# Moving the low-rank weight preparation and the bias rows of an 8-core transformer kernel ahead of its last blocks

## The chip, the cores and the metric

The kernel runs on the 8 cores of one Trainium2 chip. The time is that of the slowest core, in microseconds (us). Cores 0 to 3 sit on one die, 4 to 7 on the other. A core has five engines with queues of their own: PE (TensorE, matrix products; PEld are its weight loads), DVE (VectorE), ACT (ScalarE), POOL (GpSimd) and SP, which here only issues DMAs. They wait for each other by semaphores. PE writes its products into eight PSUM banks.

## The reference

The input has 4 sequences of 1024 tokens with 128 features. Two stages follow each other, each as x + layernorm(stage(layernorm(x))).

```python
for l in range(6):                                    # stage 1
    q, k, v = x @ Wq + bq, x @ Wk + bk, x @ Wv + bv   # 16 heads of 8
    Qp, Kp = favor_phi(q), favor_phi(k)               # exp(u - |x|^2/2), exp(-u - |x|^2/2)
    a = causal_linear_attention(Qp, Kp, v)            # in chunks of 128, with a running state
    h1 = layer_norm(x + a @ Wo + bo)
    x = layer_norm(h1 + relu(h1 @ W1 + bf1) @ W2 + bf2)
for blk in range(3):                                  # stage 2, two low-rank linears a block
    y = gelu(layernorm(qlora_linear(h, 2 * blk)))
    h = h + qlora_linear(y, 2 * blk + 1)
# qlora_linear(x, i): x @ ((q/7.5 - 1) * scale + lora_b @ lora_a).T + bias, D = 128, rank 32
```

## The kernel before

Each core computes 512 tokens of one sequence. Tokens are handled in blocks of 256 (two chunks of 128). For each of the 6 layers there are four tasks, 24 in all: the first two blocks of a sequence give the running state that the core's own last two need. Tasks -1 to 18 run in a software pipeline (`ITERATIONS`, `STEADY`); the last eight tasks, called L0 to L3 (layer 5 of 6), P0, P1 (last layer, keys and values alone, for the state) and O0, O1 (last layer, the core's own blocks), are finished by an order written out by hand in `end()`, one for each engine. Each engine executes its list strictly in order, with semaphore waits in it. `END` lists the same steps once more, in the order in which PE fills the banks, with the bank of each: a step that writes a bank first waits (`claim`, `released`) until the step that held it before has been read.

The steps of a task are, with their names in `END`: `QP`, `KP` (query and key projections, each as two products of a high part in `project` and one of a low part in `project_low`, which waits for POOL's `x_lo`), `LQK` (`logits`), `VP` (`values`), `KT` (`keys_by_token`), `KV` (`key_values`), `SC0`, `SC1` (`scores`), `AVM` (`attend_chunks`, `attend_state`), `T`, `AT`, `WO` (`attention_by_token`, `attention_by_feature`, `out_projection`), `HT` (`h1_by_feature`), `W1a`, `W1b` (`first_product`, `first_product_low`), `W2` (`second_product`), `XD` (`x_by_feature`). Layer normalisations go DVE (sum, statistics), POOL (power -1/2), DVE (normalise).

Stage 2 starts when O0 and O1 have come out of stage 1. For both blocks p = 0, 1 and k = 0, 1, 2 it goes: `lora_first` or `lora_folded` on PE, `hidden_statistics` on DVE, power on POOL, `hidden` on DVE, `normed_feat` on PE, `gelu` on ACT. The chain of a block starts with DVE's `output_gain`, `output_bias`, `output_statistics`, `centred_output`, `input_sum`, `input_statistics` and `first_h`, and PE's `h_feat` takes the result of `first_h`. Bank 4p+i of block p holds, for i = 0, the running sum and h; for i = 1, 3, the first products; for i = 2 the normed transposes. The biases are put into the banks ahead of the products by `add_row`, a product of the identity with a bias row.

The weights of stage 2 are prepared on the chip: DVE's `dequantise` and `scale_weights`; PE's `lora_b_by_rank` turns six rank-32 matrices; `second_weight_rows` builds two matrices by rows; `lora_weights(1)` two and `lora_weights(0)` four matrices, each matrix one product of 128 and one of 32 rows; `folded_weights` multiplies two pairs; ACT copies each result out of its bank. Before the change all this stands on PE behind the attention of O1, partly between the pieces of the two feed-forwards, and `banks_free(0)`, `banks_free(1)` let the bias rows of a block start only when all of its four banks are free and the folded weights are copied:

```python
for bank in range(4 * p, 4 * p + 4):
    released(pe, bank, HELD_LAST[bank])
pe.wait_ge(wm_ready, 1)
```

## Time and profile before

| | |
|---|---|
| Median of 3 runs | 347.11 us (346.73 to 347.42) |
| The profiled execution's own time | 348.92 us |
| Its span, slowest core (3) | 347.2 us |
| PE busy | 322.9 us (93%) |
| DVE, ACT, POOL busy | 249.4, 217.1, 157.8 us |

The span runs from a core's first instruction to its last; the execution's own time has 1.72 us around it. The profile is of the slowest core. A matmul of 4-byte floats is recorded as two instructions, so x10 in a row of `add_row` means five bias rows.

### The profile page before, as it was taken

The page shows a single profiled execution, that of the slowest core. Times are in us where ns is not written, and L with a number is a line of the kernel's source. Part 1 is how long each engine was busy: PE and PEld are TensorE (multiplying, and loading weights), DVE is VectorE, ACT ScalarE, POOL GpSimd, SP SyncE. Part 2 cuts the span into 40 slices and gives each one's busy share as a digit, 9 for nine tenths or more (in the row PEclk, how much of TensorE's full clock was granted, in tenths as well). Part 3 has the DMA queues.
Part 4 walks back from the last instruction along what each step waited for, and adds up shares of the span by engine and source line. Part 5 has one row for each costly group of instructions (what it writes and reads, how often), then busy time and mean ns, then how long its engine had stood idle before and what let it go on. Part 6 is the DMA issues. An engine that isn't in the chain of part 4 may idle for free.

```text
span 347.2 us, 15251 instructions; the slowest of 8 cores (344.0 to 347.2 us)
## 1 busy us (share of the span) xinstructions
PE 322.9 (93%) x6411; PEld 270.6 (78%) x6411; DVE 249.4 (72%) x565; ACT 217.1 (63%) x463; POOL 157.8 (45%) x237
## 2 busy tenths in 40 slices
PE   7788999999999999999999999999999978898993
PEld 7666888888887888887888887888787855686683
DVE  6658678778777777885887886787796476748265
ACT  3545876776885777785687677668657673462141
POOL 4602546543754462573454475247457620253132
PEclk9999999999999999999999999999999998998799
DMA  7102200120101022001022001106000000000000
GB/s 166 52 17 79 65 5 2 34 62 24 44 4 34 2 64 65 3 2 34 4 63 64 3 3 34 34 33 171 13 4 2 3 2 2 4 2 0 1 3 30
DMA packets 4535, 10.67 MB, mean 31 GB/s; under 512 B 652, under 2 KB 2004, under 8 KB 4468
## 3 DMA queue, kind: packets, MB, share of 16 engines
q1 hardware_dynamic: 3936, 9.33, 9.3%
q8 instruction: 52, 0.85, 1.0%
q10 hardware_dynamic: 532, 0.37, 0.5%
q14 instruction: 15, 0.12, 0.1%
HBM read 9.44 MB, written 0.26 MB: 28 GB/s over the span
## 4 chain that ended last, share of the span: by engine, by line
PE 84%; issue 5%; DVE 4%; POOL 3%; ACT 3%; POOLq 0%; DVEq 0%; ACTq 0%
PE banks L512 11%; PE banks L661 11%; PE banks L483 10%; PE banks L583 7%; PE banks L598 7%; PE banks L641 6%; PE banks L591 6%; PE banks L532 4%; PE banks L648 3%; PE banks L607 3%; PE banks L616 3%; PE banks L560 2%; PE banks L548 2%; PE banks L805 2%; PE banks L565 1%
## 5 line engine op out<-in xcount | busy, mean ns | idle before, releaser
L1368 DVE TENSOR_TENSOR scores_masked<-banks,causal 128x1024 f32<-128x1024 f32 x88 | 103.6, 1220 | 25.1 <-PE banks L483 23.2
L1764 POOL TENSOR_TENSOR ln_rstd<-ln_var_eps,minus_half 128x2 f32<-128x2 f32 x22 | 15.4, 700 | 80.5 <-DVE ln_var_eps L1388 80.4
L512 PE MATMUL banks<-scores_masked,v_padded 128*32 128x128 f32 x1408 | 45.5, 274 | 3.5 <-issue 3.5
L483 PE MATMUL banks<-phi_q_by_parity,phi_k 32*64 32x128 f32 (+1 forms) x1408 | 42.2, 338 | 2.7 <-ACT phi_q L1054 1.1
L661 PE MATMUL banks<-w_ffn,ff_feat 128*128 128x128 f32 x352 | 43.9, 276 | 0.0
L512 PEld LDWEIGHTS banks<-scores_masked,v_padded 128*32 128x32 f32 x1408 | 38.3, 110 | 5.3 <-issue 5.1
L661 PEld LDWEIGHTS banks<-w_ffn,ff_feat 128*128 128x128 f32 x352 | 41.4, 191 | 0.8 <-ACT ff_feat L1119 0.4
L1119 ACT ACTIVATE ff_feat<-banks,tables_by_feature 128x256 f32<-128x256 f32 x88 | 36.8, 478 | 7.3 <-PE banks L648 5.8
L1037 ACT ACTIVATE lines_squares<-banks,b_qk 128x256 f32<-128x256 f32 x92 | 36.2, 476 | 6.8 <-PE banks L565 6.8
L483 PEld LDWEIGHTS banks<-phi_q_by_parity,phi_k 32*64 32x64 f32 x1408 | 28.1, 133 | 13.4 <-issue 3.9
L1054 ACT ACTIVATE phi_q<-banks 128x512 f32<-128x512 f32 x22 | 13.2, 598 | 37.6 <-PE banks L583 37.6
L1768 POOL TENSOR_TENSOR ln_rstd<-ln_var_eps,minus_half 128x2 f32<-128x2 f32 x22 | 15.4, 699 | 33.6 <-DVE ln_var_eps L1396 33.6
L1047 ACT ACTIVATE phi_q_by_parity<-banks,other_head_bias 128x512 f32<-128x512 f32 x44 | 30.1, 692 | 0.3 <-PE banks L583 0.3
L641 PE MATMUL banks<-h_feat_hi,w_hi 128*128 128x256 f32 x88 | 26.1, 321 | 0.0
L1787 POOL TENSOR_TENSOR x_feat_lo<-x_feat,x_feat_hi 128x256 fp32r<-128x256 f32 x24 | 17.7, 738 | 16.0 <-ACT x_feat L1091 14.4
L1792 POOL TENSOR_TENSOR h_feat_lo<-h_feat,h_feat_hi 128x256 fp32r<-128x256 f32 x22 | 16.5, 749 | 18.7 <-ACT h_feat L1103 18.7
L1080 ACT ACTIVATE attn_num_den<-banks,den_eps 128x512 f32<-128x512 f32 x22 | 15.1, 687 | 14.3 <-PE banks L532 13.2
L1415 DVE TENSOR_SCALAR x_normed_cur<-ln_in,ln_stats,ln_rstd 128x128 f32<-128x128 f32 x40 | 13.9, 389 | 13.9 <-POOL ln_rstd L1768 13.7
L1440 DVE SCALAR_TENSOR_TENSOR state<-banks,head_parity,state 128x32 f32<-128x32 f32 x84 | 17.2, 246 | 7.9 <-PE banks L548 5.7
L641 PE MATMUL banks<-h_feat_hi,w_lo 128*128 128x256 f32 x88 | 22.6, 280 | 0.0
L583 PE MATMUL banks<-lines_squares,w_lines 32*64 32x256 f32 x368 | 17.1, 410 | 3.8 <-ACT lines_squares L1037 1.4
L1087 ACT ACTIVATE attn_feat<-banks 128x256 f32<-128x256 f32 x22 | 8.5, 386 | 18.2 <-PE banks L598 18.0
(155 smaller groups left out, 741.3 us busy)
## 6 DMA issues: line engine op xcount, KB each, us to landing
w_ffn<-packed_w_ffn SPq DMA_DIRECT2D x6, 512.0 KB, 4.0
layer_rows<-packed_layer_rows SPq DMA_DIRECT2D x5, 512.0 KB, 3.7
w_attn<-packed_w_attn SPq DMA_DIRECT2D x5, 256.0 KB, 2.7
x_in_tok<-x SPq DMA_DIRECT2D x4, 128.0 KB, 5.3
q_int<-packed_q_int SPq DMA_DIRECT2D x1, 384.0 KB, 5.2
q_bias_rows<-packed_q_bias SPq DMA_DIRECT2D x1, 384.0 KB, 8.2
layer_rows<-packed_layer_rows SPq DMA_DIRECT2D x1, 320.0 KB, 6.5
out<-x_tok SPq DMA_DIRECT2D x2, 128.0 KB, 1.7
```

What stands on the lines that cost most here:

```text
L483: return nc.tensor.matmul(P[where, g, CH * at:CH * at + CH * (halves.stop - halves.start)], k, q.rearrange("p h a i -> p (h a i)"), start= ...
L512: ins = nc.tensor.matmul(attn_bank(f)[to:to + 32, CH * s:CH * s + CH], VP[:, buf, s, 8 * f + 2 * g + par, :], SM[:, f, g, 1 - s, :, par, : ...
L583: ins = nc.tensor.matmul(logit_banks(t, keys)[to:to + 64, f, :], w.rearrange("p h c -> p (h c)"), QS[rg, t % 2, keys, what, :], start=(wha ...
L591: ins = nc.tensor.matmul(chunks(step, t)[:, s, :], feats[:, CH * s:CH * s + CH], w, start=True, stop=True)
L598: ins = nc.tensor.transpose(chunks(step, t)[:, s, :], tok[:, s, :], IDN[:, :])
L641: nc.tensor.matmul(half(step, t, i), w[:, l % 2, 128 * f:128 * f + 128], HFH[:, buf, :], start=(i == 0 and n == 0), stop=False, skip_group ...
L661: ins = nc.tensor.matmul(chunks("W2", t)[:, s, :], Y[:, t % 2, f, CH * s:CH * s + CH], WD[:, l, f, :], start=(first and s == 0 and f == ti ...
L1037: ins = nc.scalar.activation(QS[:, t % 2, n, what, :], half(step, t), function, bias=BQK[:, LAYERS * n + l:LAYERS * n + l + 1], scale=S_X)
L1047: return nc.scalar.activation(QE[:, t % 2, :, par, :].rearrange("p (f q) i -> p f q i", f=2), logit_banks(t, False).rearrange("p f (q i) - ...
L1119: ins = nc.scalar.activation(Y[:, t % 2, f, :], half(step, t, i), ACT.Relu, bias=column("bf1", t // NBLK * FT + f))
L1368: nc.vector.tensor_tensor(SM[:, f, 2 * pair:2 * pair + 2].rearrange("p g s h a i -> p g s (h a i)"), by_chunk_, MASK[:, :, :, :, :].rearra ...
L1787: nc.gpsimd.tensor_tensor(XL[:, t % 2, :], XT[:, t % NBLK, :], XH[:, t % 2, :].bitcast(F32), ALU.subtract).then_inc(xl_ready, 1)
```

## The change

- The preparation of the stage-2 weights gets steps of its own in `END` (`RANK`, `WROWS`, `WEFF0`, `WEFF1`, `WEFF2`, `WFOLD`), with banks claimed and emptied as for any other step. `lora_b_by_rank` turns three matrices at a time (two transposes in place of six; ACT copies three pieces of 32 rows in place of two). It stands between P1's key projection and `h1_by_feature(L3)`, `second_weight_rows` ahead of O0's projections, and `lora_weights`, now in three pieces of two matrices, among O0's projections and ahead of `logits(O0)`. `folded_weights` comes behind the first product of stage 2. DVE's `dequantise` and `scale_weights` move ahead accordingly.
- `banks_free` becomes `bank_free`, for one bank. The first bias row stands ahead of `attention_by_token(O1)`, two among the feed-forwards of O0 and O1, three between the last `second_product` and `h_feat(0)`, and two behind `h_feat(0)`.
- The orders of all four engines in `end()` are rewritten; on ACT `gelu_table` moves from behind `attn_copy(O0)` to behind `next_h(0, 0)`; on DVE `first_h(0)` moves ahead of `output_bias(1)`; on POOL `weights_1_lo(5)` comes first, and `x_tokens(L0)`, `x_tokens(L1)`, whose results nothing reads, are left out. O1's logits keep banks 4 to 7; their step moves ahead of `scores(O0, 1)` as before, but now ahead of `keys_by_token(O0)`, and O1's projections ahead of `values(O0)`.

The diff, cut to its core (eight columns of indentation are taken off):

```diff
+       ("W1b", L3, (4,)), ("VP", P1, (7,)), ("W1a", L3, (5,)), ("LQK", P1, (2, 3)), ("W2", L3, (4,)), 
+       ("XD", L2, (7,)), ("WROWS", O1, (1,)), ("QP", O0, (4,)), ("KP", O0, (6,)), ("WEFF1", O1, (7,)), 
+       ("WEFF0", O1, (1,)), ("XD", L3, (7,)), ("WEFF2", O1, (0,)), ("KT", P1, (6,)), ("LQK", O0, (0, 1, 2, 3)), 
+       ("QP", O1, (4,)), ("KP", O1, (6,)), ("VP", O0, (7,)), ("KV", P1, (7,)), ("SC0", O0, (0, 1, 2, 3)), 
...
+def wanted(t):
+
+    return t < 0 or full_task(t + NBLK)
+
+
+def wanted_to(t):
+
+    return sum(wanted(u) for u in range(-NBLK, t + 1))
 
...
+def pair_of_rows(step, n=128):
+
...
         def lora_b_by_rank():
+            claim(pe, "RANK", O1)
             pe.wait_ge(q_in, 48)
-            pe.wait_ge(scores_masked, 4 * nth(O1) - 1)
-            for w in range(NW):
-                ins = nc.tensor.transpose(rank_bank(w), LB[:, w, :], IDN[:, :])
-            ins.then_inc(lb_full, 1)
-
-        def lora_weights(n):
-
-            if n == 0:
-                pe.wait_ge(wr_ready, 1)
+            for n in range(2):
+                ins = nc.tensor.transpose(pair_of_rows("RANK", 32 * QBLK)[:, D * n:D * n + D],
+                                          LB[:, QBLK * n:QBLK * n + QBLK, :].rearrange("p w r -> p (w r)"), IDN[:, :])
+            fill("RANK", O1, ins)
+
+        def lora_weights(k):
...
+            claim(pe, step, O1)
             pe.wait_ge(dq_step, 2)
-            pe.wait_ge(lb_ready, 1)
-            for w in range(4) if n == 0 else range(4, NW):
-                nc.tensor.matmul(weight_bank(w), QW[:, w, :], IDN[:, :], start=True, stop=False)
-                ins = nc.tensor.matmul(weight_bank(w), LA[:, w, :], LBT[:, w, :], start=False, stop=True)
-            ins.then_inc(we_full[n], 1)
+            emptied(pe, "RANK", O1)
+            for i in range(2):
+                w, to = 2 * k + i, pair_of_rows(step)[:, D * i:D * i + D]
+                nc.tensor.matmul(to, QW[:, w, :], IDN[:, :], start=True, stop=False)
+                ins = nc.tensor.matmul(to, LA[:, w, :], by_rank(w), start=False, stop=True)
+            fill(step, O1, ins)
 
         def second_weight_rows():
-
+            claim(pe, "WROWS", O1)
             pe.wait_ge(dq_step, 2)
-            pe.wait_ge(lb_ready, 1)
+            emptied(pe, "RANK", O1)
             for k in range(QBLK - 1):
-                w, bank = 2 * k + 1, P[:, WEIGHT_ROWS_BANK, D * k:D * k + D]
-                nc.tensor.matmul(bank, IDN[:, :], QW[:, w, :], start=True, stop=False)
-                ins = nc.tensor.matmul(bank, LBT[:, w, :], LA[:, w, :], start=False, stop=True)
-            ins.then_inc(wr_full, 1)
...
-            pe.wait_ge(wr_ready, 1)
-            for n in range(2):
-                pe.wait_ge(we_ready[n], 1)
+            claim(pe, "WFOLD", O1)
+            emptied(pe, "WROWS", O1)
+            emptied(pe, "WEFF1", O1)
+            emptied(pe, "WEFF2", O1)
             for k in range(QBLK - 1):
-                ins = nc.tensor.matmul(P[:, FOLDED_BANK, D * k:D * k + D], WR[:, k, :], WE[:, 2 * k + 2, :],
+                ins = nc.tensor.matmul(pair_of_rows("WFOLD")[:, D * k:D * k + D], WR[:, k, :], WE[:, 2 * k + 2, :],
                                        start=True, stop=True)
-            ins.then_inc(wm_full, 1)
-
-        def banks_free(p):
-
-            for bank in range(4 * p, 4 * p + 4):
-                released(pe, bank, HELD_LAST[bank])
-            pe.wait_ge(wm_ready, 1)
-            pe.wait_ge(qb_in, 16)
-            pe.wait_ge(qbs_ready, 1)
+            fill("WFOLD", O1, ins)
+
+        def bank_free(p, bank):
+
+            released(pe, 4 * p + bank, HELD_LAST[4 * p + bank])
 
         def h_feat(p):
 
...
@@ -811,6 +817,8 @@
             pe.wait_ge(hf_ready[p], k + 1)
             for s in range(CPT):
                 chunk = slice(CH * s, CH * s + CH)
+                if s == 0:
+                    emptied(pe, f"WEFF{k}", O1)
                 ins = nc.tensor.matmul(q_half(L_1[k], p)[:, chunk], HF[:, k % 2, p, chunk], WE[:, 2 * k, :],
                                        start=False, stop=(k == 0), skip_group_check=True)
             if k == 0:
@@ -819,6 +827,7 @@
         def lora_folded(k, p):
 
             pe.wait_ge(gelu_done[p], k + 1)
+            emptied(pe, "WFOLD", O1)
             for s in range(CPT):
...
-            second_product(L2, "W1b", (2, 3))
+            lora_b_by_rank()
             h1_by_feature(L3)
...
+            second_weight_rows()
             project(O0, "QP", 0)
             project(O0, "KP", D)
+            project_low(O0, "QP", 0)
+            lora_weights(1)
             project_low(O0, "KP", D)
-            project_low(O0, "QP", 0)
...
+            lora_weights(0)
             x_by_feature(L3)
+            lora_weights(2)
+            keys_by_token(P1)
             logits(O0)
+            project(O1, "QP", 0)
+            project(O1, "KP", D)
+            project_low(O1, "QP", 0)
+            project_low(O1, "KP", D)
             values(O0)
...
             key_values(O1)
             attend_chunks(O1, (1,))
             attend_state(O1)
-            lora_b_by_rank()
+            bank_free(0, 3)
+            add_row(L_1[1], QB[:, 2, :], 0)
...
-            second_weight_rows()
             first_product_low(O0, "W1a", (0, 1))
+            bank_free(0, 0)
+            add_row(SUM, QBS[:, :], 0)
             second_product(O0, "W1b", (2, 3))
             h1_by_feature(O1)
             second_product(O0, "W1a", (0, 1))
+            first_product(O1, "W1a", (0, 1))
...
+            bank_free(0, 1)
+            add_row(L_1[0], QB[:, 0, :], 0)
             second_product(O1, "W1b", (2, 3))
             second_product(O1, "W1a", (0, 1))
-            lora_weights(0)
+            add_row(L_1[2], QB[:, 4, :], 0)
+            bank_free(1, 1)
+            add_row(L_1[0], QB[:, 0, :], 1)
+            bank_free(1, 3)
+            add_row(L_1[1], QB[:, 2, :], 1)
+            h_feat(0)
+            add_row(L_1[2], QB[:, 4, :], 1)
+            lora_first(0, 0)
+            bank_free(1, 0)
+            add_row(SUM, QBS[:, :], 1)
             folded_weights()
-            banks_free(0)
-            add_row(L_1[1], QB[:, 2, :], 0)
-            add_row(SUM, QBS[:, :], 0)
-            banks_free(1)
-            add_row(SUM, QBS[:, :], 1)
-            add_row(L_1[0], QB[:, 0, :], 1)
-            add_row(L_1[0], QB[:, 0, :], 0)
-            h_feat(0)
-            add_row(L_1[2], QB[:, 4, :], 0)
-            lora_first(0, 0)
             lora_first(1, 0)
-            add_row(L_1[2], QB[:, 4, :], 1)
+            bank_free(0, 2)
+            normed_feat(0, 0)
             h_feat(1)
-            normed_feat(0, 0)
+            lora_second(0, 0)
             lora_first(0, 1)
-            add_row(L_1[1], QB[:, 2, :], 1)
             lora_folded(0, 0)
-            lora_second(0, 0)
+            add_h(0)
             lora_first(1, 1)
+            add_second(0, 0)
             lora_first(2, 0)
+            bank_free(1, 2)
             normed_feat(0, 1)
-            add_h(0)
             normed_feat(1, 0)
             lora_folded(0, 1)
             lora_folded(1, 0)
             lora_second(0, 1)
-            add_second(0, 0)
             lora_first(2, 1)
...
@@ -1120,29 +1137,26 @@
                                            bias=column("bf1", t // NBLK * FT + f))
             drain(step, t, ins)
 
+        def prepared(step, to):
+            full(act, step, O1)
+            drain(step, O1, nc.scalar.activation(to.rearrange("p w d -> p (w d)"), pair_of_rows(step), ACT.Copy))
+
         def lora_b_by_rank():
-            act.wait_ge(lb_full, 1)
-            for n, w in enumerate((range(0, 4), range(4, NW))):
-                ins = nc.scalar.activation(LBT[:, w[0]:w[-1] + 1, :].rearrange("p w d -> p (w d)"),
-                                           P[0:32, n, 0:D * len(w)], ACT.Copy)
-            ins.then_inc(lb_ready, 1)
...
+
+        def lora_weights(k):
+            prepared(f"WEFF{k}", WE[:, 2 * k:2 * k + 2, :])
...
             h1_exact(L3)
+            lora_b_by_rank()
+            lines_squares(P1, "KP", 1)
             hidden_layer(L3, "W1b", (2, 3))
...
+            second_weight_rows()
+            lines_squares(O0, "QP", 0)
+            lora_weights(1)
+            lines_squares(O0, "KP", 1)
+            lora_weights(0)
+            x_hi(L3)
+            lora_weights(2)
+            x_exact(L3)
             keys_by_token(P1)
-            lines_squares(O0, "KP", 1)
-            lines_squares(O0, "QP", 0)
-            x_hi(L3)
-            x_exact(L3)
             phi_q_of_parity(O0, 0)
             phi_k(O0)
-            phi_q(O0)
-            phi_q_of_parity(O0, 1).then_inc(q_read, 1)
+            phi_q_of_parity(O0, 1)
+            phi_q(O0).then_inc(q_read, 1)
...
             h1_hi(O1)
             h1_exact(O1)
             hidden_layer(O1, "W1b", (2, 3))
             hidden_layer(O1, "W1a", (0, 1))
-            lora_weights(1)
-            lora_weights(0)
-            folded_weights()
             h_by_features(0)
             next_h(0, 0)
+            gelu_table()
+            folded_weights()
+            gelu(0, 0)
             h_by_features(1)
-            gelu(0, 0)
+            next_h(1, 0)
             next_h(0, 1)
...
+            dequantise()
             feed_forward_sum(L2)
             statistics_2(L2)
-            add_state(P0, 0)
-            add_state(P0, 1)
+            second_biases()
+            values(P1)
             normalise_2(L2)
+            scale_weights()
             feed_forward_sum(L3)
...
+            input_statistics(0)
             statistics_2(O1)
-            input_statistics(0)
             output_gain(1)
+            first_h(0)
             output_bias(1)
             output_statistics(1)
-            first_h(0)
             centred_output(1)
+            hidden_statistics(0, 0)
             input_sum(1)
             input_statistics(1)
...
-            x_tokens(L1)
+            h1_tokens(L3)
             h1_lo(L3)
             layer_rstd_2(L2)
-            h1_tokens(L3)
-            x_tokens(L2)
             x_lo(L2)
             layer_rstd_2(L3)
+            x_lo(L3)
+            x_tokens(L2)
             x_tokens(L3)
-            x_lo(L3)
```

## Rows read from the trace of the kernel before

**Rows 1.** The page: the span, and three of its costliest groups of instructions.

```profile
span 347.2 us, 15251 instructions; the slowest of 8 cores (344.0 to 347.2 us)
...
L1764 POOL TENSOR_TENSOR ln_rstd<-ln_var_eps,minus_half 128x2 f32<-128x2 f32 x22 | 15.4, 700 | 80.5 <-DVE ln_var_eps L1388 80.4
...
L1037 ACT ACTIVATE lines_squares<-banks,b_qk 128x256 f32<-128x256 f32 x92 | 36.2, 476 | 6.8 <-PE banks L565 6.8
...
L1047 ACT ACTIVATE phi_q_by_parity<-banks,other_head_bias 128x512 f32<-128x512 f32 x44 | 30.1, 692 | 0.3 <-PE banks L583 0.3
```

**Rows 2.** The fastest core: its span and mean granted TensorE clock.

```profile
core 4: 344.0 us, clock 0.993
```

**Rows 3.** The chain of waits, end of stage 1 to stage 2: start, us, what.

```profile
301.34 0.70 ACT attn_num_den L1080
...
306.05 0.22 PE banks L772 x2
...
307.51 0.43 PE banks L648 x2
...
315.17 0.22 PE banks L762 x2
...
318.30 0.73 issue
319.04 1.04 PE banks L782 x4
...
320.84 4.61 PE banks L805 x10
325.45 0.79 PE banks L798 x4
```

**Rows 4.** Stretches: busy time of each engine, granted clock (PEclk), DMA.

```profile
247.00:300.00 53.00, 47.15 (x992) 38.36 (x982) 37.67 (x81) 31.56 (x65) 21.58 (x30) 0.97 0.01 2
...
285.00:295.00 10.00, 8.27 (x228) 6.13 (x228) 6.60 (x10) 2.90 (x5) 0.00 (x0) 0.83 0.01 2
...
320.80:325.40 4.60, 4.56 (x11) 3.69 (x12) 0.17 (x1) 0.00 (x0) 0.69 (x1) 0.50 0.01 2
...
330.00:335.00 5.00, 4.82 (x35) 4.01 (x34) 2.71 (x9) 2.54 (x5) 1.38 (x2) 1.00 0.02 3
```

**Rows 5.** DVE in order of time: start, us, line, operation.

```profile
267.59 1.54 DVE L1404 TENSOR_SCALAR h_normed<-ln_in,ln_stats,ln_rstd 128x128 f32<-128x128 f32 x2 [0.81 <-POOL ln_rstd L1764]
...
310.07 0.42 DVE L1470 TENSOR_TENSOR ln_in<-banks,h_bias_tok 128x256 f32<-128x256 f32 x1 [2.19 <-PE banks L661]
...
314.18 0.61 DVE L1573 SCALAR_TENSOR_TENSOR x_tok<-phi_k_tok,out_norm_rstd,x_in_tok 128x128 f32<-128x128 f32 x2 [0.42 <-POOL out_norm_rstd L1749]
315.21 0.42 DVE L1470 TENSOR_TENSOR ln_in<-banks,h_bias_tok 128x256 f32<-128x256 f32 x1 [0.42 <-PE banks L661]
...
318.59 0.60 DVE L1557 TENSOR_SCALAR x_tok<-x_tok,out_norm_stats,out_norm_rstd 128x128 f32<-128x128 f32 x2
...
330.64 0.43 DVE L1302 BATCH_NORM_STATS2 out_norm_stats<-banks 128x6 f32<-128x256 f32 x1 [0.98 <-PE banks L814]
```

**Rows 6.** ACT in order of time: gelu's table, `next_h(0, 0)`, `gelu(0, 0)`.

```profile
295.05 1.28 ACT L1194 ACT_TABLE_LOAD   x1
...
326.56 0.47 ACT L1202 ACTIVATE x_normed<-banks,tables_by_feature 128x256 f32<-128x256 f32 x1
...
330.19 0.56 ACT L1207 ACTIVATE lines_squares<-banks,tables_by_feature 128x256 f32<-128x256 f32 x1 [0.40 <-PE banks L832]
```

**Rows 7.** The chain of waits around the last blocks' logits.

```profile
272.54 1.02 PE banks L583 x16
...
278.93 1.12 PE banks L583 x32
...
285.22 2.01 PE banks L583 x32
...
288.52 1.15 issue
```

203 lines of the change are left out of this document (93 added, 110 removed).

## The prediction

> **What bounds the kernel now.** Start with the spans of the cores: core 3 is slowest at 347.2 us [rows 1], core 4 ends at 344.0 [rows 2], so the order of the program sets the end and a core's own luck adds up to 3 us. Then the chain of waits, from its end backwards. The last 21.75 us begin with `h_feat(0)` at 325.45 [rows 3], PE's first product of stage 2. Ahead of it PE does nothing but preparation: from 315.17, the end of O1's feed-forward, four matrices, a wait, the fold (1.04), ACT's copy of it, and five bias rows in 4.61 us [rows 3]. That is 10.28 us. What is the input of `h_feat(0)` doing meanwhile? DVE in order of time: `first_h(0)` ran at 318.59 and was done at 319.19 [rows 5]. So for 6.26 us stage 2 waited for weights and bias rows alone. The stretches show why the rows are dear: the clock over 320.8 to 325.4 is 0.50 of full speed, that is 1.2 GHz [rows 4]. It fell after PE had waited 0.73 us ahead of the fold (318.30) and 0.76 us behind it (319.04 + 1.04 to 320.84 [rows 3]). Earlier, over 247 to 300, PE is busy 47.15 of 53 us [rows 4]: 5.85 us of holes, into which work can be moved, but not more.
>
> **Part 1, what leaves the path behind O0's attention.** `second_weight_rows` runs from 306.05 to 307.51, 1.46 us for two matrices [rows 3]; it and the like pair of `lora_weights(1)` stand inside the feed-forwards. Two bias rows take their place. A row costs 4.61 / 5 = 0.92 us at half clock, so 0.46 at full. O0's `second_product` thus ends 1.46 - 0.46 = 1.0 earlier, O1's 2 x 1.0 = 2.0 earlier. The bias row ahead of `attention_by_token(O1)` costs nothing: it lies, as the six transposes did, under ACT's `attn_copy` of 0.70 us at 301.34 [rows 3]; without that cover it would cost 0.46. `lora_weights(0)` and the old wait and fold go too, so PE is ready for `h_feat(0)` at 315.17 - 2.0 + 3 x 0.46 = 314.55, 10.9 us earlier than before.
>
> **Part 2, what is late next.** It is DVE and POOL, the layer norms of O0. DVE reads O0's feed-forward at 310.07, now 309.1. From there to the end of `input_sum(0)` at 314.79 it is 4.72 us [rows 5], and nothing in it changes, so 313.8. Then DVE takes `feed_forward_sum(O1)`, whose product is ready at 313.2. From there to `first_h(0)` it was 3.38 us (315.21 to 318.59 [rows 5]), with `output_bias(1)` and `output_statistics(1)` between, about 0.6 each, which now come later. That leaves 2.2; since POOL's power (0.70 [rows 1]) stands in it I take 2.5: `first_h(0)` runs from 316.35 to 316.95 (0.60 [rows 5]). `h_feat(0)` starts at 317.0 instead of 325.45, 8.45 us earlier. Between 314.55 and 317.0 PE waits 2.4 us. That is more than the waits after which the clock fell before, so I count the first products at half clock.
>
> **Part 3, what the new order gives back.** Before, block 1's norms were finished while PE prepared. Now they meet block 0's. From `h_feat(0)`, with its 0.79, ACT's copy and `lora_first(0, 0)`, it is 2.2 us to `hidden_statistics(0, 0)`: 319.2. DVE then has `input_sum(1)`, `input_statistics(1)` (0.6 each) ahead of `hidden(0, 0)`, which starts at 321.15 and not 320.6; then `first_h(1)`, 321.9 to 322.5. `h_feat(1)` starts at 322.55, and from it to `hidden_statistics(0, 1)` I take 1.75 us, ACT's copy behind `gelu(0, 0)` included: 324.3. Before it was at 330.64 [rows 5]. The gain is 6.3 us. From there on both blocks go in step as before: 347.2 - 330.64 = 16.56 us of layer-norm round trips in which nothing is removed but a bias row of 0.46. I leave that row against what is left of the half clock.
>
> **Part 4, work with other cover.** `gelu_table` costs a load of 1.28 us [rows 6] and a small activation. It moves from a place where ACT waits for DVE to between `next_h(0, 0)` and `gelu(0, 0)`: the end of the first was 327.03, the second began at 330.19 [rows 6], a hole of 3.16 us, longer in the new order. Load, activation and the copy of the fold (0.4) are 1.9 us. Hidden; without cover 1.9. SUM's row and the fold on PE (0.92 and 1.04 at half clock) lie under the same round trip of DVE and POOL. `bank_free` waits for masks and sums read microseconds before. The reads of the bias rows and weights come by SP's queue far earlier; no DMA moves.
>
> **Part 5, the middle, which pays.** Eight matrices' worth of work (4 x 1.46 = 5.84 us) and two transposes now stand ahead of `logits(O0)`. Up to there the new order gains: `normalise_1(L3)` took 1.54 us at 267.59 [rows 5], where two DVE instructions of that shape take 0.60 together (318.59 [rows 5]). It was stretched while POOL ran `x_tokens(L1)`, which is dropped, and PE no longer stands waiting for it. Stepping through I get `logits(P1)` at 271.5, not 272.54 [rows 7]. Behind it: logits 1.02, two halves of `second_product` and a transpose 2.03, so 274.55; then four pieces 5.84, projections 0.7, two transposes 0.7: `logits(O0)` starts at 281.8 instead of 278.93 [rows 7], 2.85 late. Then 1.12 of logits, 2.35 for four exponentials (0.69 each, overlapping a little), four `lines_squares` of 0.476 [rows 1]: `logits(O1)` at 287.1 instead of 285.22, 1.9 late. Part is absorbed since O1's projections are no longer hurried. The next four exponentials end on a wait of 1.15 us at 288.52 [rows 7], PE standing for O1's query logits to be read. Before, `logits(O1)` took 2.01 at a clock of 0.83 over 285 to 295 [rows 4, 7], and 1.12 at full clock. With full clock now, this stall ends 1.0 us later than before, with half clock 1.9. Its ends are nothing (everything fits the holes of 5.85 us) and 2.85 (nothing absorbed). I take 1.3, nearest the case of full clock, as PE has fewer holes ahead of it. Behind it the order of steps is the old one up to O1's attention.
>
> **A rule of the skill that speaks against the change.** The Trainium skill, "TensorE: Matmul & The Clock Gate", section "Part 1: The HAM clock gate", says that the throttled clock is the default and that activity releases it. By that rule removing dense work from just ahead of stage 2 costs what stage 2 then runs at half clock; that is rival B. The trace agrees so far as the clock of 0.50 stood behind PE's waits [rows 4].
>
> The Trainium skill, "SBUF — State Buffer", section "Who interferes with whom", lets VectorE in its two-port modes and GpSimd exclude each other for a whole instruction. By it the dropped `x_tokens` are worth about 0.9 us on DVE, which is what the row of 1.54 against 0.60 shows [rows 5].
>
> **Sum.** 6.3 - 1.3 = 5.0 us. The profiled execution took 348.92 us, 1.72 around its span, and the median of the runs shown is 347.11, 1.81 less. I forecast a profile with a span near 342.2 and a median of 347.11 - 5.0 = 342.1 us.
>
> **The rivals.** A measurement of this kernel tells about 0.2% (0.7 us) from no change.
>
> - A, this forecast: 340.3 to 343.9, which covers 0.4 to 2.2 in the middle and a us of clock in the end. Chance 0.52.
> - B, the clock: PE waits 2.4 us ahead of `h_feat(0)` and then works in short bursts, so it stays at 1.2 GHz through the two blocks' products. Over 330 to 335 PE is busy 4.82 of 5 us [rows 4]; at half clock each such us takes up to two. Four to six us of it cost 2 to 3 us: 344.5, range 343.9 to 346.4. For it speaks the fall after waits of 0.73; against it that core 4, with the same waits, lost far less. Chance 0.20.
> - C, the middle is free: preparation goes into holes wholly and the clock is up where `logits(O1)` stands: 6.3 + 0.46 + up to 1 for products at full clock, 7.5 us: 339.5, range 338.5 to 340.3. Chance 0.17.
> - D, slower: `second_weight_rows` stands on PE's queue ahead of O0's projections and waits for DVE's `scale_weights`, which stands behind `normalise_2(L2)`. I put its end at 273.8 and PE's arrival at 274.55. Every us beyond this slack of 0.75 delays everything, and ACT's queue, where O0's `lines_squares` stand behind the copies, with it. It decides from a lateness of 5.0 + 0.75 = 5.8 us; at 7 us the time is 348.4. A us late is easily had, six are not. Chance 0.06 for this side.
> - E, no change: the copies on ACT ahead of O0's queries and the late `logits(O0)` carry 2.85 whole, and B takes the rest: 346.8. Nothing else speaks for it. Chance 0.03. The last 0.02 is for gains under 0.7 us above B's range or over 8.6.
>
> **Range and chances.** From C's middle to the far end of most of B: 339.5 to 345.7; A's own is 340.3 to 343.9. Faster by over 0.2%: A, B, C and most of the rest, 0.91. Same: 0.03. Slower: 0.06.
>
> **What would show it.** `h_feat(0)` near 318.3 (317.0 + 1.3) with PE's wait ahead of it ended by DVE's `first_h(0)`; the row of `logits(O0)` near 281.8 and the wait ahead of `attend_chunks(O0)` ending near 291; `hidden_statistics(0, 1)` near 325.6, and 16 to 17 us from it to the end; ACT's table load without a wait behind it. Wrong it would be if `logits(O0)` stood where it did (then C), if the clock is 0.50 beyond 326 (B), or if PE waits for `scale_weights` (D).

## The result, and the profile after

| | before | after |
|---|---|---|
| Median | 347.47 us (20 runs) | 345.46 us (20 runs) |
| Ratio, 95% interval | | 0.9952 (0.9935 to 0.9969) |
| Span of the profiled execution, slowest core | 347.2 us (core 3) | 343.4 us (core 1) |
| Span, median of the eight cores | 345.2 us | 342.5 us |

By the ratio the change is worth 1.7 us (0.0048 of 347.5), not 5.0. The value 345.46 lies in the range and the sign is as forecast, but the size is a third of it. The medians count every execution and the ratios leave out those in which a die was disturbed, so kernels are compared by their ratios.

Two cores of the execution after (span, mean granted clock):

```profile
core 1: 343.4 us, clock 0.993
...
core 3: 342.7 us, clock 0.999
```

Read core 3 on, which the rows of before also show. The chain of waits of the kernel after, from the preparation to O1's attention; L780 and L770 are the products of 128 rows, L781 and L771 those of 32, L566 a projection:

```profile
271.98 1.09 PE banks L589 x16
...
275.27 0.22 PE banks L780 x2
275.49 0.41 PE banks L781 x2
275.91 0.42 PE banks L780 x2
276.32 0.41 PE banks L781 x2
276.74 0.67 PE banks L566 x4
...
282.61 0.59 PE banks L622 x4
283.19 1.14 PE banks L589 x32
...
303.78 0.70 ACT attn_num_den L1097
```

Every row from 271.98 to 283.19 is PE's: the four pieces of 1.46 us lie on the path to `logits(O0)`, none of them in a hole. `logits(O0)` is at 283.19 where [rows 7] have 278.93, and O1's `attn_copy` at 303.78 where [rows 3] have 301.34. Beside the logits of O1 (288.20) DVE masks the first scores, in two instructions without a gap from 287.86 to 290.21. PE waits 0.47 us for the second of them, and `attend_chunks(O0)`, which started at 289.67 before, starts at 291.76.

DVE in order of time, the same core (start, us, line, operation, idle time before it in brackets). L1486 are the two `feed_forward_sum`, L1573 `first_h(0)`, the last row `hidden_statistics(0, 1)`; they answer to [rows 5]:

```profile
311.85 0.42 DVE L1486 TENSOR_TENSOR ln_in<-banks,h_bias_tok 128x256 f32<-128x256 f32 x1 [1.46 <-PE banks L667]
...
316.49 0.42 DVE L1486 TENSOR_TENSOR ln_in<-banks,h_bias_tok 128x256 f32<-128x256 f32 x1
...
318.44 0.59 DVE L1573 TENSOR_SCALAR x_tok<-x_tok,out_norm_stats,out_norm_rstd 128x128 f32<-128x128 f32 x2
...
326.25 0.43 DVE L1317 BATCH_NORM_STATS2 out_norm_stats<-banks 128x6 f32<-128x256 f32 x1 [1.99 <-PE banks L822]
```

The chain goes from `first_h(0)` straight into `h_feat(0)`, no bias row between; PE has waited 1.4 us for it, on all eight cores. It starts at 319.08 where [rows 3] have 325.45 on the chain:

```profile
318.51 0.53 DVE x_tok L1573 x2
...
319.08 0.71 PE banks L802 x4
```

ACT there, with `next_h(0, 0)`'s end, gelu's table, the copy of the fold, and `gelu(0, 0)`; they answer to [rows 6]:

```profile
320.11 0.47 ACT L1216 ACTIVATE x_normed<-banks,tables_by_feature 128x256 f32<-128x256 f32 x1
320.60 1.28 ACT L1208 ACT_TABLE_LOAD   x1
...
322.00 0.37 ACT L1142 ACTIVATE w_eff_folded<-banks 128x256 f32<-128x256 f32 x1
324.07 0.57 ACT L1221 ACTIVATE lines_squares<-banks,tables_by_feature 128x256 f32<-128x256 f32 x1 [1.70 <-PE banks L841]
```

Behind the copy ACT is idle for 1.70 us, waiting for PE: table and copy are hidden.

All eight cores at the same five places, medians over the cores of one profiled execution each, in us. "Rest" is from `hidden_statistics(0, 1)` to the end of the span.

| | `logits(O0)` | `attn_copy(O1)` | `h_feat(0)` | `hidden_statistics(0, 1)` | rest |
|---|---|---|---|---|---|
| before | 278.3 | 299.5 | 323.1 | 328.6 | 16.6 |
| after | 282.5 | 303.25 | 318.55 | 326.0 | 16.5 |

So between the places: +3.75 up to O1's attention, -8.3 (23.6 to 15.3) from there to `h_feat(0)`, +1.9 (5.5 to 7.4) to `hidden_statistics(0, 1)`, nothing behind it. The last part of the gain and the giving back are what the prediction said (8.45 and 2.15). The middle costs three times its 1.3.

### The profile page after: what moved, and what is told of

Same layout as the page of the kernel before. It is cut to its first block and busy times, and to the rows that moved or that the text cites. A ratio compares the mean times of both kernels' runs of the same rounds, so it can differ in the third digit from the quotient of the medians.

```text
span 343.4 us, 15258 instructions; the slowest of 8 cores (340.8 to 343.4 us)
## 1 busy us (share of the span) xinstructions
PE 320.5 (93%) x6407; PEld 268.7 (78%) x6407; DVE 243.5 (71%) x565; ACT 217.3 (63%) x465; POOL 154.8 (45%) x233
## 5 line engine op out<-in xcount | busy, mean ns | idle before, releaser
L1803 POOL TENSOR_TENSOR x_feat_lo<-x_feat,x_feat_hi 128x256 fp32r<-128x256 f32 x24 | 17.7, 739 | 27.2 <-ACT x_feat L1108 14.6
L1784 POOL TENSOR_TENSOR ln_rstd<-ln_var_eps,minus_half 128x2 f32<-128x2 f32 x22 | 15.3, 695 | 27.4 <-DVE ln_var_eps L1411 27.3
L1097 ACT ACTIVATE attn_num_den<-banks,den_eps 128x512 f32<-128x512 f32 x22 | 15.1, 688 | 13.1 <-PE banks L538 12.1
L1431 DVE TENSOR_SCALAR x_normed_cur<-ln_in,ln_stats,ln_rstd 128x128 f32<-128x128 f32 x40 | 12.0, 343 | 13.7 <-POOL ln_rstd L1784 13.7
L1317 DVE BATCH_NORM_STATS2 ln_stats<-ln_in 128x6 f32<-128x256 f32 x44 | 18.9, 430 | 0.8
```

Source lines behind the costliest of these rows:

```text
L1317: return nc.vector.bn_stats(to.rearrange("p s k -> p (s k)"), src.rearrange("p s e -> p e s"))
L1803: nc.gpsimd.tensor_tensor(XL[:, t % 2, :], XT[:, t % NBLK, :], XH[:, t % 2, :].bitcast(F32), ALU.subtract).then_inc(xl_ready, 1)
```

## The experiments

The ratio of each is to the kernel before, run on the same chip in the same session.

| kernel | median, us | ratio (95%) |
|---|---|---|
| preparation's products left out | 342.89 | 0.9853 (0.9826 to 0.988) |
| order of the middle as before | 347.56 | 0.9995 (0.9977 to 1.0013) |
| two pieces behind the last `second_product` | 342.20 | 0.9838 (0.9809 to 0.9867) |
| dummies in the waits around `h_feat(0)` | 346.62 | 0.9970 (0.995 to 0.999) |
| padded: low-rank operands of 128 rows | 342.42 | 0.9839 (0.9814 to 0.9865) |
| grouped: products of one size together | 344.10 | 0.9887 (0.9862 to 0.9913) |
| padded and two pieces late | 341.40 | 0.9812 (0.9787 to 0.9838) |
| two bias rows out of the feed-forwards | 347.29 | 0.9968 (0.9946 to 0.999) |
| before, padded | 342.99 | 0.9854 (0.9823 to 0.9885) |
| padded, `x_tokens` kept | 343.67 | 0.9878 (0.9849 to 0.9906) |
| padded, two pieces late, dummies | 341.46 | 0.9819 (0.9792 to 0.9847) |
| before, dummies around the fold | 345.63 | 0.9949 (0.9932 to 0.9967) |

**The products left out.** What is the preparation in the middle worth at all? Each of the four pieces shrinks to one product of 8 columns, and the weights of stage 2 are not computed. The edit to `lora_weights`; that to `second_weight_rows` is alike:

```diff
-                    for i in range(2):
-                        w, to = 2 * k + i, pair_of_rows(step)[:, D * i:D * i + D]
-                        nc.tensor.matmul(to, QW[:, w, :], IDN[:, :], start=True, stop=False)
-                        ins = nc.tensor.matmul(to, LA[:, w, :], by_rank(w), start=False, stop=True)
+                    ins = nc.tensor.matmul(pair_of_rows(step)[:, 0:8], QW[:, 2 * k, :], IDN[:, 0:8], start=True, stop=True)
```

> The changed kernel, with the products of second_weight_rows and lora_weights left out: each of the four pieces is one product of 8 columns, and ACT copies whatever the bank holds (the weights of stage 2 are not computed). Theory 1, the preparation itself is what the middle pays (PE had no hole over 272 to 283 in the changed kernel): logits(O0) moves from 282.5 (median core) to about 278.3, since the old waits for x_by_feature(L3) come back, and the attention of O1 ends 3 to 4 us earlier, near 299.5; time 3 to 4 us under the changed kernel. Theory 2, the new order of the middle costs and the preparation lies in holes: the attention of O1 ends less than 1 us earlier.

Measured: 342.89. By the ratios (0.9853 for 0.9952) that is 3.4 us under the kernel after, for 5.8 us of products less. The pieces do cost in the middle. Where the other 2.4 us go stays open, and so do the two places that the expectation names.

**The order of the middle.** The order of before up to the attentions, with the pieces put into it; the tail of after.

```diff
-("XD", L2, (7,)), ("WROWS", O1, (1,)), ("QP", O0, (4,)), ("KP", O0, (6,)), ("WEFF1", O1, (7,)),
-("WEFF0", O1, (1,)), ("XD", L3, (7,)), ("WEFF2", O1, (0,)), ("KT", P1, (6,)), ("LQK", O0, (0, 1, 2, 3)),
+("W1a", L3, (4,)), ("LQK", P1, (2, 3)), ("W2", L3, (5,)), ("XD", L2, (7,)), ("KT", P1, (6,)), ("WROWS", O1, (1,)),
+("QP", O0, (4,)), ("KP", O0, (7,)), ("WEFF1", O1, (2,)), ("WEFF0", O1, (0,)), ("VP", P1, (6,)), ("WEFF2", O1, (3,)), ("XD", L3, (7,)), ("LQK", O0, (0, 1, 2, 3)),
```

> The changed kernel from the end of O1's attention on; before that, all four engines in the order of the kernel before, with lora_b_by_rank and the four pieces of preparation put in at about the same places as in the changed kernel, and x_tokens(L0), x_tokens(L1) left out as there. Theory 1 (the preparation costs, the order is neutral or helps): the attention of O1 ends at 303 to 305, as in the changed kernel or up to 1.5 us later. Theory 2 (the new order costs 2 us or more): it ends at 301.5 or earlier and the kernel is 1.5 to 2.5 us faster than the changed one.

Measured: 347.56, no gain left in the time, which is that of the slowest core; over the executions the median core still ends 1.1 us earlier than that of the kernel before. On the median core `logits(O0)` is at 282.9 and `logits(O1)` at 289.5, where after has 282.5 and 287.65: the new order is worth 1.1 us at O1's attention (304.3 against 303.25). The theory that the order costs is refuted; what it costs is what was put into it.

**Two pieces late.** `lora_weights(1)` and `(2)` behind the last `second_product`, where PE waits for `first_h(0)`, and three bias rows behind `lora_first(1, 0)`.

```diff
+                    lora_weights(1)
+                    lora_weights(2)
                     h_feat(0)
                     add_row(L_1[2], QB[:, 4, :], 0)
...
                     lora_first(1, 0)
+                    bank_free(1, 1)
+                    add_row(L_1[0], QB[:, 0, :], 1)
+                    bank_free(1, 3)
+                    add_row(L_1[1], QB[:, 2, :], 1)
```

> The changed kernel with lora_weights(1) and (2), 2.9 us of PE, taken out of the middle and put behind the last second_product, ahead of h_feat(0), where PE waited 1.4 us for first_h(0); three of its bias rows go behind lora_first(1, 0), into the wait of 1.3 us there. Theory 1: the middle gets 2 to 2.9 us shorter, h_feat(0) is held up by at most 0.4 us, and the time is 1.6 to 2.9 us under the changed kernel. Also PE waits less there, so fewer cores fall to half clock and the slowest of eight gains some tenths more. Theory 2 (order of the middle costs): the middle gets under 1 us shorter and the time stays within 0.5 us of the changed kernel's.

Measured: 342.20. `logits(O0)` 279.4, O1's `attn_copy` 300.0 (3.2 earlier than after), `h_feat(0)` 315.7. Two pieces of 1.46 us out of the middle bring 3.0 at `logits(O0)`, and behind the feed-forwards they cost 0.4: PE no longer waits for `first_h(0)`, and from O1's `attn_copy` to `h_feat(0)` it is 15.7 us for 15.3, on all eight cores.

**Dummies in the waits around `h_feat(0)`** (rival B).

```diff
+                    bank_free(0, 2)
+                    keep_warm(6, 2)
                     h_feat(0)
...
-                    bank_free(0, 2)
+                    keep_warm(5, 2)
                     normed_feat(0, 0)
```

> The changed kernel with dummy products in PE's two waits: six of 0.22 us ahead of h_feat(0), five ahead of normed_feat(0, 0), nothing else changed. Theory 3, that the time lies in the clock: in the changed kernel single cores drop to half clock in stage 2 (core 1: clock 0.993, 343.4 us, core 0 0.997, 340.8 us) and the slowest of eight sets the time; with the dummies no core drops there, the slowest core comes to 0.8 us of the median core and the time is 1 to 1.5 us lower. If the clock is no matter: within 0.3 us of the changed kernel, or slower by what the dummies delay.

The clock of rival B does fall in the kernel after, on cores 1 and 5 alone. Core 1 in two stretches (the last three figures, behind the engines' busy times: PEclk, DMA share, GB/s):

```profile
318.00:326.00 8.00, 5.84 (x33) 4.60 (x34) 4.94 (x18) 4.30 (x9) 2.38 (x4) 0.93 0.00 1
326.00:335.00 9.00, 7.91 (x51) 6.77 (x50) 5.09 (x16) 2.61 (x5) 2.72 (x4) 0.87 0.01 3
```

From `hidden_statistics(0, 0)` to the last DVE instruction core 1 takes 20.85 us, core 3, at 1.00, 19.54. With the dummies it is 19.5 on all eight. Yet the time is 346.62 (0.9970 for 0.9952), no better. In the profiled execution four cores lose clock in the preparation, where one did in that of the kernel after. The dummies stand behind it and cannot be the cause, so what they bring and what this costs are mixed in the time. Core 3 of this kernel, two stretches in which PE is busy throughout:

```profile
275.00:280.00 5.00, 5.00 (x28) 3.79 (x29) 0.98 (x4) 2.56 (x7) 0.94 (x2) 0.99 0.00 0
280.00:284.00 4.00, 4.00 (x22) 2.77 (x28) 0.00 (x0) 1.67 (x5) 0.18 (x1) 0.50 0.00 0
```

So B takes 1.3 us of two cores. In the execution after, the slowest was one of them (343.4), but core 2 ended at 342.9 at full clock: 0.5 us of the time. But what lowers the clock in a stretch without a hole? The rows of the chain say where to look: 0.41 for a product of which the first in a row takes 0.22.

**Padded.** The low-rank operands get 128 rows, 96 of them zero, written once by POOL in iteration 9. The same products, no longer between weights of 128 and 32 rows.

```diff
-        LA = sb("lora_a", [32, NW, D])
+        LA = sb("lora_a", [128, NW, D])
-        LBT = sb("lora_b_by_rank", [32, QBLK, 2, D])
+        LBT = sb("lora_b_by_rank", [128, QBLK, 2, D])
...
+                    if it == 9:
+                        pool.memset(LA[:, :, :], 0.0).then_inc(pad_ready, 1)
+                        pool.memset(LBT[:, :, :, :], 0.0).then_inc(pad_ready, 1)
```

> The changed kernel with the low-rank operands of 32 rows widened to 128 rows, the rows above 32 being zeros that POOL writes in iteration 9; the result is the same, each matrix is now two products of 128 rows. In the changed kernel a matrix takes 0.83 us (records of 0.41 per product), while a pair of records of 128-row products back to back takes 0.22. Theory W, that the alternation between 128-row and 32-row weights holds PE up: a matrix takes 0.44 to 0.5, the four pieces 3.6 to 4.0 us in place of 5.84, the attention of O1 ends 1.5 to 2.3 us earlier, and no core drops to half clock between 275 and 288. Theory N, that the products cost what they cost whatever their rows: no change within 0.3 us.

Its chain on core 1, the pair of `second_weight_rows` (L781 the products of 128 rows, L782 the padded ones) and the projections behind it:

```profile
274.94 0.22 PE banks L781 x2
275.17 0.22 PE banks L782 x2
275.39 0.22 PE banks L781 x2
275.62 0.22 PE banks L782 x2
275.84 0.48 PE banks L567 x4
...
279.92 1.20 PE banks L590 x32
```

Beside the chain of after: 0.22 each for 0.22, 0.41, 0.42, 0.41, and 0.48 for the projection instead of 0.67. Each change of size, 128 to 32 rows or back, costs 0.19 to 0.20, behind the last two pieces 0.15. Eight matrices have sixteen: some 3 us. From `logits(P1)` to `logits(O0)` every core at full clock takes 11.15 us in the kernel after and 8.27 here, 2.88 less. Measured, `logits(O0)` comes at 279.4 (3.1 earlier than after) and O1's `attn_copy` at 300.4 (2.9 earlier), 342.42 us in all. No core loses clock in the preparation.

**Grouped.** Two products of 128 rows, then two of 32: half the changes of size, no padding.

```diff
+                    for low in range(2):
                         for i in range(2):
...
+                            a, b = (LA[:, w, :], by_rank(w)) if low else (QW[:, w, :], IDN[:, :])
+                            ins = nc.tensor.matmul(to, a, b, start=(not low and i == 0), stop=bool(low),
+                                                   skip_group_check=True)
```

> The changed kernel, with the products of each piece in another order: both 128-row products first, then both of 32 rows, so two switches a piece and not four. Theory W (switching costs): a piece goes from 1.46 to about 1.1 us, the middle gets 1.0 to 1.5 us shorter. Theory R (a 32-row product is itself slow, whatever stands before it): 0.22 + 0.22 + 0.41 + 0.41 = 1.26, 0.8 us in all. Theory N: no change.

The chain of core 3, a piece, a projection, a piece:

```profile
274.25 1.08 PE banks L783 x8
275.34 0.68 PE banks L566 x4
...
276.13 1.08 PE banks L772 x8
```

A piece takes 1.08, between 1.46 and 0.88, and the projection behind it still 0.68. `logits(O0)` comes 1.0 and O1's `attn_copy` 0.8 earlier than after, and of the change's 0.9952 and the padded 0.9839 the ratio 0.9887 lies near the middle. These places carry what came before them; from `logits(P1)` to `logits(O0)` it is 9.61 us on all eight cores, 1.54 less than after, where padding saves 2.88. The same operands with half the switches: it is the switch that costs, not the 32 rows, with which a piece would have taken 1.26.

**Padded and two pieces late**, the two edits together.

> two_pieces_late (lora_weights(1) and (2) ahead of h_feat(0)) with the 128-row operands of padded. By theory W the two pieces left in the middle take 1.8 and not 2.9 us, and those ahead of h_feat(0) fit its wait; if PE is still without holes in the middle the time falls by 0.5 to 1.1 us against two_pieces_late (0.9838 of before), to 0.981 to 0.982. If the middle has come to be set by ACT and DVE (the old waits for x_by_feature(L3)), it stays at 0.984.

Measured: 341.40, `logits(O0)` 278.5, `h_feat(0)` 314.4, median span 338.0. The two savings overlap, as both draw on the same 5.8 us.

**Two bias rows out of the feed-forwards**, put behind the last `second_product`.

```diff
-                    bank_free(0, 0)
-                    add_row(SUM, QBS[:, :], 0)
                     second_product(O0, "W1b", (2, 3))
...
+                    second_product(O1, "W1b", (2, 3))
+                    second_product(O1, "W1a", (0, 1))
+                    bank_free(0, 0)
+                    add_row(SUM, QBS[:, :], 0)
                     bank_free(0, 1)
                     add_row(L_1[0], QB[:, 0, :], 0)
-                    second_product(O1, "W1b", (2, 3))
-                    second_product(O1, "W1a", (0, 1))
```

> The changed kernel with the two bias rows that stand among the feed-forwards of O0 and O1 moved behind the last second_product, into PE's wait of 1.4 us for first_h(0). If the chain of layer norms behind O0's feed-forward sets h_feat(0), that chain starts up to 0.1 us earlier only, since ACT's ff_feat was waited for 0.35 us behind each row: within 0.3 us of the changed kernel. If the rows among the feed-forwards were on the path, 0.4 to 0.9 us faster.

Measured: `h_feat(0)` 318.4 against 318.55, 15.3 us behind O1's `attn_copy` in both; the ratio, 0.9968, is not told apart from the change's 0.9952. The chain of layer norms sets `h_feat(0)`, not the rows on PE.

**The kernel before, padded.** The same padding, none of the change. This is the run that says what the change is worth without the switches.

> The kernel before, with the low-rank operands widened from 32 to 128 rows by zeros, so that its eight low-rank products stop switching PE between weights of 128 and 32 rows. In the kernel before, all eight stand on PE behind the attention of O1. Theory W (each switch costs about 0.2 us, whatever stands around it): a pair of matrices falls from 1.46 to about 0.9 us here too, eight matrices save about 2.3 to 2.9 us, all of it ahead of h_feat(0), and the time falls by that: ratio 0.992 to 0.9935. The loss in the change's middle then is no matter of the new place; the change moved a dear piece of work from one place on the path to another. Rival K (the place: the switch is dear only among the projections, where weight loads of 128 rows stand close by): the records stay near 0.4 and the ratio is within 0.003 of 1.

Its chain on core 3, from the last matrix through the wait, the fold, ACT's copy and the five bias rows to `h_feat(0)`, beside [rows 3]; then the stretch in figures:

```profile
312.60 0.22 PE banks L765 x2
312.82 0.73 issue
313.55 0.70 PE banks L784 x4
314.27 0.39 ACT w_eff_folded L1147
314.67 0.35 issue
315.02 2.40 PE banks L807 x10
317.42 0.44 PE banks L800 x4
```

```profile
311.20:317.40 6.20, 4.69 (x31) 4.11 (x30) 5.32 (x20) 0.98 (x2) 2.62 (x4) 1.00 0.00 1
```

A ratio of 0.9854, more than the forecast 0.992, because two things fell together: the products 0.22 for 0.41, and the five bias rows 2.40 for 4.61, the fold 0.70 for 1.04. The waits of 0.73 and 0.35 + 0.39 stand there as they did; the clock is 1.00 all the same, on all eight cores.

**The kernel before, dummies around the fold.** Three dummy products in each of the two waits.

```diff
+                    released(pe, 2, HELD_LAST[2])
+                    keep_warm(3, 2)
                     folded_weights()
+                    keep_warm(3, 2)
                     banks_free(0)
```

> The kernel before, with three dummy products of 0.22 us in each of PE's two waits around folded_weights; nothing else is changed. Theory V (the waits of 0.73 and 0.76 us let the clock fall, as the prediction took it): the dummies fill them, the clock stays at 1.00 over the fold and the five bias rows, which fall from 4.6 to about 2.4 us, and the time falls by 2 to 2.5 us: ratio 0.993 to 0.994. Theory P (the run of products that switch between weights of 128 and 32 rows just ahead lowers the clock, the waits do not; for it speaks that the padded kernel before has the same two waits at a clock of 1.00): the clock falls all the same, to 0.50 over most of the bias rows, and the ratio is 0.998 to 1.002.

PE in order of time, core 3 (a row's duration runs into the next, as ends are modelled), and the stretch:

```profile
317.60 0.94 PE L467 MATMUL banks<-identity 128*128 128x128 f32 x6
318.40 0.68 PE L782 MATMUL banks<-w_eff,w_eff_rows 128*128 128x128 f32 x4
...
319.87 0.67 PE L805 MATMUL banks<-q_bias_rows,identity 128*128 128x256 f32 x2
...
322.10 0.61 PE L798 MATMUL banks<-identity,x_tok 128*128 128x128 f32 x4
```

```profile
314.40:322.10 7.70, 7.59 (x44) 6.17 (x43) 5.38 (x19) 0.98 (x2) 2.88 (x4) 1.00 0.00 1
```

The five rows take 322.10 - 319.87 = 2.23 us, 2.40 on the chain, where [rows 3] have 4.61, and the clock stays at 1.00 there on all cores. So neither theory holds alone: the clock fell where the switching products and the waits stood together, and filling the one or removing the other keeps it up. Six dummy products bring 1.8 us (0.9949), as much as the whole change (0.9952).

**`x_tokens` kept.** POOL does the two dropped `x_tokens` again, results unused, in the padded kernel.

```diff
                     h1_lo(L1)
+                    x_dropped(L0, 1)
                     x_lo(L0)
...
                     x_lo(L1)
+                    x_dropped(L1, 2)
                     h1_tokens(L3)
```

> The padded kernel with POOL doing the two x_tokens again that the change dropped (same shapes, same places, results unused). Theory X (POOL's operations stretch DVE's normalise_1(L3), as the row of 1.54 us against 0.77 after the change suggests): the row of normalise_1(L3) goes from 0.77 back to about 1.5, logits(P1) comes 0.5 to 0.9 later, and the time is 0.3 to 0.9 us above the padded kernel's: ratio to before 0.985 to 0.987. Rival (the dropped work was off the path, the stretch hidden by PE's own work): the row grows but logits(O0) moves by under 0.2 us and the ratio stays at 0.984.

Chain of core 1 with them:

```profile
268.39 0.68 POOL x_tok L1806
...
269.15 0.93 POOL x_tok L1808
...
271.58 0.81 POOL h_feat_lo L1817
```

343.67 us, 1.25 over the padded kernel (the intervals overlap at their edges), and `logits(O0)` and `attn_copy(O1)` 1.2 and 0.9 later. The price came, more than the forecast 0.3 to 0.9, and not by the forecast's way. What is late is POOL's own queue: `h1_lo(L3)` (L1817) stands behind the two instructions, and PE waits for it. DVE's `normalise_1(L3)` takes 1.02 us in both kernels, but that does not test the theory, as the restored instructions begin only at its end (on core 1 at 268.35, while it runs from 267.45). Beside them stands DVE's `dequantise` now, and that one is stretched; core 1 of the padded kernel, then of this one:

```profile
267.98 0.55 DVE L1498 TENSOR_SCALAR q_weights<-q_int 128x768 f32<-128x768 int32 x1
...
268.39 1.10 DVE L1498 TENSOR_SCALAR q_weights<-q_int 128x768 f32<-128x768 int32 x1
```

**Padded, two pieces late, dummies** around `h_feat(0)`.

> The fastest kernel so far (padded, two pieces behind the last second_product), with dummy products in PE's two remaining waits around h_feat(0). Theory: its low-rank products keep the clock up by now, so the dummies find little to win; on the cores whose clock still falls behind h_feat(0) they are worth up to 0.9 us, and the time is 340.5 to 341.6 (ratio 0.979 to 0.982). Rival (the clock at the end of stage 1 is what still bounds the slowest core): 339.5 to 340.4, ratio 0.976 to 0.979. If the dummies outlast the waits, 342.

341.46 against 341.40: nothing. Without the dummies no core lost clock around `h_feat(0)` either, so there was none to win. What stays is half clock over the last 0.4 to 3.2 us of each core.

## Why the prediction was right in part and missed the size

**Part 1 and 2, right in the path, with terms off that cancel.** `h_feat(0)` waits for `first_h(0)` and for nothing else, and the two parts carry 8.3 us of 8.45 on the median core. But a bias row in place of a pair of matrices does not bring 1.0 us: behind each row PE waits 0.35 for ACT's `ff_feat`, which the pair had covered, and the wait for `first_h(0)` is 1.4 us and not 2.4. Against that the norms of O0 take 6.6 us from `feed_forward_sum(O0)` to `first_h(0)` (311.85 to 318.44), where 7.25 were taken.

**Part 3, right.** From `h_feat(0)` to `hidden_statistics(0, 1)`: forecast 7.3, measured 7.17 on core 3; from there to the end 16.5.

**Part 4, right.** Table load and copy are covered with 1.70 us to spare.

**Part 5, the middle, failed.** It took 1.3 us; on the median core it is 3.75, on core 3 2.4. The stretches of the middle, in us; the first two are the same to 0.1 us on every core at full clock, the last is a median of the eight cores:

| | before | after | order as before | grouped | padded |
|---|---|---|---|---|---|
| `logits(P1)` to `logits(O0)` | 6.46 | 11.15 | 12.13 | 9.61 | 8.27 |
| `logits(O0)` to `logits(O1)` | 6.30 | 5.07 | 6.30 | 5.07 | 5.07 |
| `logits(O1)` to O1's `attn_copy` | 15.1 | 15.7 | 14.6 | 16.0 | 16.0 |

The new order was to gain 1.0 ahead of `logits(P1)` and gained 0.5, in a place that differs by a us between kernels alike up to there. The first stretch was to grow by 3.9 and grew by 4.7: the piece of 1.46 was taken whole, but not the 0.15 to 0.19 that the instruction behind each piece pays. The second was to give back 1.0 and gave 1.2. The third was to give back 0.6, by the clock of 0.83 over 285 to 295 [rows 4] coming back, and costs 0.6 more. But in the kernel before only cores 1 and 3 lost clock there; the six others stood at 1.00, core 5 for one:

```profile
285.00:295.00 10.00, 7.80 (x257) 6.08 (x242) 7.16 (x13) 4.42 (x7) 0.00 (x0) 1.00 0.01 3
```

They had nothing to get back: O1's `attn_copy` stood at 299.4 to 299.5 on five of them and not at 301.3. The added 0.6 lies behind the start of `attend_chunks(O0)`, where the steps were taken to cost nothing new; why is not shown. The 2.4 of core 3 lie within the stated ends of 0 and 2.85, the 3.75 of a typical core above them.

The dropped `x_tokens` were worth about what was taken, 0.9: put back, they make O1's `attn_copy` 0.9 later. The Trainium skill, "SBUF — State Buffer", section "Who interferes with whom", speaks of exclusion between VectorE and GpSimd. The traces agree as far as they go: the row of 1.54, with `x_tokens(L1)` beside it, became 1.02 when it was gone, and `dequantise` went from 0.55 to 1.10 beside the restored pair. The price of the pair, put back into the padded kernel, was one of POOL's queue.

**The sum, failed.** 5.0 us was worked out on core 3's record and then taken off the median of the runs. But that execution lay 1.8 us above the median and core 3 above its fellows: the clock of 0.50 up to `h_feat(0)` it shared with five others, that of 0.83 in the middle with core 1 alone. The steps fit core 3 well (318.3 forecast, 319.08 measured; 325.6 and 326.25; a span of 342.2 and 342.7, from 347.2). The typical core went from 345.2 to 342.5, a gain of 2.7. The time gained only 1.7, as it is that of the slowest of eight cores: in the kernel after the slowest core ends 2.1 us behind the median core, a mean of 19 executions, and in the kernel before 1.4, a mean of 61. That fits single cores losing clock, as cores 1 and 5 do here, but was not taken apart.

**What bounds the kernel now, half right.** Preparation and bias rows did hold up stage 2. Why they were dear was misread. "It fell after PE had waited 0.73 us": with the same waits and no switches the clock stays at 1.00. And a pair of matrices at 1.46 us was taken as its price, when 0.58 of it and another 0.19 behind it were switches. Of the 8.3 us won in the tail, 4.8 come by padding alone (O1's `attn_copy` to `h_feat(0)`: 23.6 before, 18.8 before padded, 15.3 after), and the change carried the switches into the middle, where they cost 3 us again. With both kernels padded, the ratios are 0.9839 with the change and 0.9854 without, intervals 0.9814 to 0.9865 and 0.9823 to 0.9885, which do not tell them apart. Their median cores agree: O1's `attn_copy` +1.3 (299.1 to 300.4), `h_feat(0)` -2.2 (317.9 to 315.7), `hidden_statistics(0, 1)` +0.1 (322.9 to 323.0), span 339.45 and 339.5. Here the middle does cost 1.3, but as a chance agreement with the forecast, whose terms were others, and the new order gives back all that is left.

**The rivals.** B holds for two cores and 1.3 us of them, and filling the waits did not make the kernel faster. C fell: no piece is free. D did not come up: L780 starts right behind the second products, with no wait for `scale_weights`. E, the late `logits(O0)` carried whole, came nearest in mechanism, though not in its result: 4.2 us late there, 3.75 carried.

Open stays why some cores lose clock in the preparation of the kernel after and others, with the same products, do not. The padded kernels before and after were timed in two sessions, each against the kernel before, not against each other.

## What to carry to other kernels

Before moving a dear stretch, look whether its instructions cost what others of their length cost: products at 0.22 and 0.41 side by side in the chain were a find worth more than the move, and a padding by zeros alone (0.9854) won more than a rewrite of four engines' orders (0.9952). Price a gain on a typical core, and take it off the execution on which it was priced: stretches at half clock that only some cores have are not given back to all, and a time of the slowest of eight cores gains less than a typical core does.

## What the hardware showed that was not expected

Switching PE between weights of 128 and of 32 rows costs 0.19 to 0.20 us each way for these products: 0.41 against 0.22. The weight loads (PEld) show where it goes. Core 3 of the kernel after, a product of 32 rows behind one of 128, then core 1 of the padded kernel, where both have 128:

```profile
275.42 0.29 PEld L781 LDWEIGHTS banks<-lora_a,lora_b_by_rank 32*128 32x128 f32 x2
275.42 0.48 PE L781 MATMUL banks<-lora_a,lora_b_by_rank 32*128 32x128 f32 x2
...
274.89 0.30 PEld L782 LDWEIGHTS banks<-lora_a,lora_b_by_rank 128*128 128x128 f32 x2
...
275.00 0.39 PE L782 MATMUL banks<-lora_a,lora_b_by_rank 128*128 128x128 f32 x2
```

With one size the load starts 0.11 us ahead of its product, while the product before is running; at a change of size load and product are recorded as starting together. The Trainium skill, "TensorE: Matmul & The Clock Gate", says in "Part 2: What happens when you issue a matmul" that weight loads are pulled ahead of running matmuls when row groups don't conflict or the background buffer is the target. The traces show a load that is not pulled ahead when the size changes; which of the two conditions fails then, no run here shows.

The clock can fall while PE is recorded busy without a hole. In these traces it does so only in such stretches of switches; its other falls came behind waits of PE. Core 4 of the kernel after, behind the last piece:

```profile
279.00:281.00 2.00, 2.00 (x13) 1.52 (x12) 0.00 (x0) 1.10 (x3) 0.00 (x0) 0.99 0.00 0
281.00:284.20 3.20, 3.20 (x39) 1.80 (x38) 0.00 (x0) 1.88 (x5) 2.46 (x4) 0.50 0.02 5
```

With the operands padded no core's clock fell there, in any of the four kernels with the preparation of the change.
